# Score items in front of maxima items, in a one-core attention and mixture-of-experts layer

### What does this kernel compute?

```python
q = _apply_rope(heads(x @ Wq)); k = _apply_rope(heads(x @ Wk)); v = heads(x @ Wv)
scores = jnp.einsum('bhqd,bhkd->bhqk', q, k) / dk ** 0.5
attn = jax.nn.softmax(jnp.where(causal, scores, -jnp.inf), axis=-1)
out = jnp.einsum('bhqk,bhkd->bhqd', attn, v).swapaxes(1, 2).reshape(B, S, D) @ Wo
x = _layernorm(x + out)
g = jax.nn.softmax(x @ Wr); top2_w, top2_idx = jax.lax.top_k(g, 2)   # weights made to sum to 1
hid = relu(einsum('bsh,ehf->bsef', x, W1)); expert_out = einsum('bsef,efh->bseh', hid, W2)
x = _layernorm(x + weighted sum of the two chosen experts)
```

### Which lines change?

`frame` puts each score item on the list before the maxima items of its share, where it stood behind them; the steps in `extra` still come after both.

```diff
     for e in range(start, stop):
         share = sum(e_work[start:e + 1]) / sum(e_work[start:])
+        steps.append(("E", db, g, e))
         while n < len(maxima) and sum(m_work[:n + 1]) <= share * sum(m_work) + 1:
             steps.append(maxima[n])
             n += 1
-        steps.append(("E", db, g, e))
         steps += extra.get(e, [])
     return steps
```

### What does the profiler show before the change?

How to read it: one execution, slowest core, us unless ns; L and a number is a source line. 1 busy time by engine, 2 the same in 40 slices (tenths; PEclk the granted TensorE clock), 3 DMA queues, 4 the chain that set the end, 5 groups by cost and what they waited for, 6 DMA issues and landing times.

```text
span 813.5 us, 19142 instructions
## 1 busy us (share of the span) xinstructions
PE 719.5 (88%) x7212; PEld 444.3 (55%) x7212; DVE 551.3 (68%) x945; ACT 433.2 (53%) x546; POOL 251.9 (31%) x297
## 2 busy tenths in 40 slices
PE   6889978999999899999978999999989999998880
PEld 3544434545453444445434545444437989998870
DVE  7987777787777777886867786687842546324553
ACT  1136645665545366655545665556686556665430
POOL 5510022000303173021224500317101636776461
PEclk9679989999969899998989999999999999999786
DMA  4305332222000233020012312002202212336322
GB/s 120 83 21 131 79 117 50 52 45 55 1 3 1 54 82 77 9 49 3 2 23 62 91 41 54 2 2 69 92 20 66 77 49 78 104 89 192 106 75 84
DMA packets 45737, 49.01 MB, mean 60 GB/s; under 512 B 7024, under 2 KB 35696, under 8 KB 45648
## 3 DMA queue, kind: packets, MB, share of 16 engines
q1 hardware_dynamic: 39932, 36.30, 19.0%
q0 software_dynamic: 4544, 9.38, 3.3%
q10 hardware_dynamic: 1172, 2.11, 0.9%
HBM read 16.99 MB, written 13.47 MB: 37 GB/s over the span
## 4 chain that ended last, share of the span: by engine, by line
PE 67%; DVE 20%; ACT 7%; issue 2%; DMA 2%; POOL 1%; ACTq 1%; POOLq 0%; SPq 0%; DVEq 0%
PE opsum L903 16%; PE slot L987 12%; DVE negm L1284 11%; PE slot L960 9%; PE slot L1065 8%; ACT probs L1183 5%; PE slot L1080 5%; PE opsum L1080 4%; PE slot L971 2%; PE slot L1004 2%; PE slot L998 2%; PE opsum L927 1%; PE slot L1031 1%; PE slot L1018 1%; DVE tsin L1267 1%
## 5 line engine op out<-in xcount | busy, mean ns | idle before, releaser
L1183 ACT ACTIVATE probs<-slot 128x1024 f32<-128x1024 f32 (+1 forms) x320 | 298.2, 938 | 252.4 <-PE slot L998 143.3
L1284 DVE TENSOR_REDUCE negm<-slot 128x2 f32<-128x1024 f32 (+2 forms) x320 | 353.3, 1116 | 90.3 <-PE slot L971 67.8
L903 PE MATMUL opsum<-probs,vaug 128*32 128x256 f32 (+3 forms) x2304 | 189.3, 415 | 2.3 <-ACT probs L1183 2.2
L1597 POOL DMA_INDIRECT y_rows<-xT,xins x78 | 82.0, 1051 | 111.7 <-DVE xT L1347 99.7
L987 PE MATMUL slot<-stq,early 64*128 64x512 f32 (+3 forms) x384 | 81.0, 446 | 10.6 <-DVE negm L1284 7.9
L1065 PE MATMUL slot<-xinT,parts 128*128 128x128 f32 x624 | 86.0, 282 | 0.2
L960 PE MATMUL slot<-early,stq 62*128 62x512 f32 (+3 forms) x384 | 76.0, 424 | 11.2 <-DMA stq<-parts 5.7
L960 PE MATMUL slot<-stk,stq 62*128 62x512 f32 (+3 forms) x384 | 77.3, 431 | 7.4 <-DVE negm L1284 6.3
L903 PEld LDWEIGHTS opsum<-probs,vaug 128*32 128x32 f32 x2304 | 51.1, 112 | 59.8 <-issue 45.6
L987 PE MATMUL slot<-stq,stk 64*128 64x512 f32 (+3 forms) x384 | 77.8, 431 | 2.4 <-DVE negm L1284 1.4
L1065 PEld LDWEIGHTS slot<-xinT,parts 128*128 128x128 f32 x624 | 78.7, 198 | 1.5 <-DVE xinT L1335 0.9
(11 more groups left out here) (192 smaller groups left out, 778.8 us busy)
## 6 DMA issues: line engine op xcount, KB each, us to landing
stq<-parts SPq DMA_DIRECT2D x116, 64.0 KB
xins<-x_rows SPq DMA_DIRECT2D x78, 65.0 KB, 2.0
stk<-parts SPq DMA_DIRECT2D x64, 64.0 KB
early<-parts SPq DMA_DIRECT2D x52, 64.0 KB
yk<-y_rows SPq DMA_DIRECT2D x6, 512.0 KB, 5.0
w1s<-in_L_ffn_W_dram SPq DMA_DIRECT2D x1, 2048.0 KB, 9.7
stq<-mrow SPq DMA_DIRECT2D x126, 4.0 KB
x_rows<-blank SPq DMA_DIRECT2D x30, 65.0 KB, 2.7
```

The costliest lines, as they stand in the source:

```text
L903: mm = nc.tensor.matmul(opsum[half][32 * h:32 * h + 32, 512 - w + first:512 - w + last], vaug[g][:, j, h, :], probs[k % RING][:, bank, col ...
L1183: nc.scalar.activation(probs[m % RING][:, :, 0:wide], slot[s][:, :, 0:wide], ACT.Exp, scale=SCALE).then_inc(left[s], 1)
L1284: nc.vector.tensor_reduce(dst, src, AX.X, ALU.max, negate=True).then_inc(left[s], 1)
L1597: nc.gpsimd.indirect_dma_start(y_rows, bass.IndirectOffsetOnAxis(ap=xin[k % XB][:, D:D + 1].bitcast(U32), axis=0), y[k % YB], None).then_i ...
```

### How long did it take before?

| | |
|---|---|
| time, median of 3 runs | 819.49 us (818.47 to 824.03) |
| the profiled execution's own time | 815.27 us |
| its span in the profile | 813.5 us |
| TensorE busy | 719.5 us (88%) |
| VectorE busy | 551.3 us (68%) |
| ScalarE busy | 433.2 us (53%) |
| GpSimd busy | 251.9 us (31%) |
| chain that ended last | PE 67%, DVE 20%, ACT 7% |

### What happened to the run time?

The edit saved 0.83% of the run time.

The change made the kernel a little faster: 814.12 us, the median of 8 runs (810.24 to 817.47), against 820.0 us before (median of 8, 818.47 to 824.03). The ratio is 0.9917, with a 95% interval of 0.9894 to 0.9939. The instructions of VectorE, ScalarE, GpSimd and the queues stand in the same order in both; only TensorE's order differs.

A forecast was written before the change was run, and what follows sets the result against it. The prediction took TensorE to set the pace in the attention, with unchanged rounds of 1.38 us; 819.5 + 2.9 (longer waits between units) - 1.0 (first score items) = 821 us, within 813 to 829.

The forecast's parts named there:

- no change with a lean to slower: Whole kernel: 821 us against 819.5; chance 0.70 within 1%, 0.16 slower by over 1%, 0.14 faster by over 1%.
- the same round, so the same 1.38 us, and a sum of zero: Inside an attention unit: score and maxima items swap places, TensorE's round stays 1.38 us, so nothing is gained or lost.
- What is left is the seams: At four passages between units, TensorE's wait before transposing the maxima grows by 0.73 us each, 2.9 us together.
- The 1 us put down as gained at the first score item of a unit: Each unit's first score item no longer stands behind a maxima item waiting for its stack: 1 us gained.

### Why was the prediction right or wrong?

The forecast was 821 us, no change with a lean to slower; measured were 814.12 us, 0.8% faster. The size of the effect was small, as forecast; the sign was wrong, and so was the account of it.

**The main cause: TensorE's clock behind the routing logits** (the small matmuls that choose each token's experts; three of the four sequences have them in the middle of their attention). In the old order TensorE waits 0.68 us for ScalarE's copy, does eight matmuls of 8 columns, and then its granted clock falls to 1.2 GHz: in two traces of the kernel before behind six logits of six. In the new order at the logits it fell behind none of twelve, in four traces. The three stretches of some 70 us around the logits shrank from 223.2 us (226.0 in the second trace of before) to 209.9 us. That the clock makes most of this was shown by leaving the old order as it was and adding five matmuls on constants ahead of each of the logits: the wait ahead of them stayed (0.63 us), 0.55 us of work was added each time, and the kernel took 806.17 instead of 820.25 us, at a mean clock of 0.9455 instead of 0.923 (in its trace the clock still fell behind one of the three). An estimate from that run's stretches gives the falls 11.1 of the 13.3 us, and the new order itself the other 2.2. That it is these units was shown by changing the order in them alone: 807.99 us, against 819.16 us with the change everywhere else. The Trainium skill (TensorE: Matmul & The Clock Gate, Part 1) describes a gate between half and full rate that follows how busy TensorE has been; the traces agree on the two rates, a granted clock of 0.50 and 1.00, with 0.79 and 0.49 us for the same pair of 512 columns.

**The step that failed: "the same round, so the same 1.38 us, and a sum of zero".** By this step, reordering inside a unit costs and gains nothing. The plain round is the same, 1.39 us. But the sum took every duration at the clock of one row. At the logits the new order left TensorE other work around a wait, and the clock of the work behind it changed: 13.3 us were won in the three stretches, where the sum has nothing. The trace of before had shown two clocks: the same pair of 512 columns at 0.50 and 0.79 us.

**"What is left is the seams", 2.9 us: mis-sized, and not all of it.** At a seam, the passage from one unit to the next, a transposition on TensorE waits for VectorE to split the last maxima; the prediction let this wait grow by 0.73 us at four seams. The four waits grew from 3.35, 3.40, 3.41 and 1.08 us to 4.35, 4.42, 4.42 and 2.22 us, 4.2 us in all. But putting the last score item back behind its maxima item, which took 0.5 to 0.6 us off each, gained nothing: 815.97 us. And the forecast missed the other waits: those of maxima items for ScalarE to free a slot grew from 1.5 to 10.3 us, those of score items for VectorE shrank from 9.3 to 2.7 us, and TensorE's waits in all, from the second output copy to the last, went from 42.5 to 52.4 us.

**What the order costs at an equal clock.** Runs of one kernel differ in their clock, so time can be set against clock. A straight line through 25 runs of before gives 0.64 us less for each 0.001 of clock. In the mean the whole change lies 5.6 us above this line and the change outside the two units around the logits 7.7 us; the change in these two units alone lies 0.2 us above it, and the old order with the added matmuls 1.5 us, about its 3 x 0.55 us of added work. These are estimates: only one run of before (809.27 us at 0.937) has a clock as high as most of the others, and without it the four are 4.3, 6.7, -1.1 and -0.3 us. So the new order is the slower one as the forecast had it, but not in the units around the logits, though TensorE's waits grew there too (to 47.6 us in all with the change in these alone). A wait added is not a microsecond lost.

**The 1 us put down as gained at the first score item of a unit** was not there: the waits of maxima items for their stack are 5.6 us, 5.7 before.

**The sum as it came out.** The clock went from 0.923 to 0.940 in the mean, which is some 11 us by the line; less the 5.6 us that the order costs at an equal clock, 5 to 6 us are left, and 5.9 were measured. Both figures come from the same runs, so that they add up proves nothing further. In the trace the losses stand in the last stretch, which has the fourth seam (71.20 to 78.32 us, clock 1.00 to 0.93), and at the start (5.2 us up to the first stretch). That the measured time lies within 7 us of the forecast is luck: half of a gain of some 11 us, which it did not have, was lost again to a cost three times its own (5.6 against 2.9 - 1.0 = 1.9 us).

**Open.** Why the clock holds behind the logits in the new order: the wait there is 0.16 us shorter, a maxima item of 512 columns stands just ahead of it, and the products with V follow the logits at once, where in the old order a maxima item of 128 columns stood between; none of these was tried alone. With the old order at the logits and the new one elsewhere the clock fell once in three, so the old order does not force it. What lowers the clock in the last stretch and elsewhere in the new order stays open too: the position of the last score item does not decide it, the change in the two units alone and the change outside them each made the last stretch some 5 us longer, and the same added matmuls that won 14 us in the old order lost 5.9 us in the new one.

### What carries over to other kernels?

Where TensorE sets the pace, as here, a change of order has two prices: its waits, and the clock that the work behind them gets. Read the granted clock of each stretch beside its waits before calling a round unchanged, and look for places where TensorE waits and then does matmuls of a few columns, as here at the logits. Compare the times at equal clock, over many runs, before calling one order better; and try added matmuls only as an experiment, since what won 1.9% in one order lost 0.7% in another.

### What did the runs show of the hardware that was not expected?

Added work made the kernel faster: 0.55 us of matmuls on constants ahead of each of the logits took it from 820.25 to 806.17 us. A fall of the clock lasted far longer than the wait ahead of it: behind a wait of 0.68 us and eight small matmuls, a stretch took up to 5.5 us more (76.2 us against an estimated 70.7), and the granted clock over 221 to 234 us in the trace of before was 0.50 while TensorE was busy for 12.94 of the 13 us:

```profile
221.00:234.00 13.00, 12.94 (x95) 6.90 (x95) 5.85 (x15) 4.23 (x6) 0.00 (x0) 0.50 0.01 3
```

And one trace can mislead on the sign: of the two orders, the profiled runs differed by 2.2 us one way and the medians by 5.9 us the other.
